# Seven products of zeros between the small products that fold the query and key weights

### Which function is being tuned?

```python
feat_proj = (feats @ fc_w + fc_b).reshape(bs, n, HEADS, dim).transpose(0, 2, 1, 3)
q = feat_proj @ q_w + q_b
k = feat_proj @ k_w + k_b
logits = q + jnp.swapaxes(k, -1, -2)
masked = logits + (1.0 - adj_mat[:, None]) * NEG
attn = jax.nn.softmax(leaky_relu(masked, 0.01), axis=-1)
out = (attn @ feat_proj).transpose(0, 2, 1, 3).reshape(bs, n, HEADS * dim)
out = out @ fp_w + fp_b + feats
```

### What was edited?

Behind each of the first seven of the eight per-head products in `fold_qk`, one more product of zeros, 128x128 by 128x512 in bf16, is issued. It writes the bank that the first `rows0` will use later. The signal to VectorE stays on the eighth small product.

```diff
                         mm = pe.matmul(out_bank[:, 2 * h:2 * h + 2], fcwT[:, h, :], qkw, start=True, stop=True)
+                        if h < H0 - 1:
+                            pe.matmul(banks[bank_of[g, "rows0", ()]][:, :], zeros[:, 0:P], zeros[:, :], start=True, stop=True)
                     mm.then_inc(sig.qk_folded, 1)
```

### Where does the old version spend its time?

The page is one execution under the profiler, slowest core; times in us unless marked ns, Lnnn a source line. Parts: engine busy times, 40 slices in busy tenths (PEclk is TensorE's granted clock), DMA queues, the critical chain, the costliest instruction groups (busy, mean ns, idle before and its releaser), DMA issues.

```text
span 134.1 us, 2700 instructions; the slowest of 8 cores (131.5 to 134.1 us)
## 1 busy us (share of the span) xinstructions
PE 122.3 (91%) x787; PEld 91.5 (68%) x787; DVE 114.7 (86%) x387; ACT 92.0 (69%) x223; POOL 53.4 (40%) x95
## 2 busy tenths in 40 slices
PE   6999999999999999999999999999998897888710
PEld 2389564679579975999898978777686754645210
DVE  6736279997999999999999989589789997999991
ACT  4002279999999889969832596765699678999300
POOL 2000408406003892095076276914341634182341
PEclk9995599999999999999999999999999999999985
DMA  4699971000000000000000000000000000001012
GB/s 128 178 287 232 329 234 45 5 0 0 2 0 5 0 0 0 7 0 2 0 5 0 0 0 0 10 0 0 0 0 0 0 5 0 0 0 39 7 39 78
DMA packets 4574, 5.49 MB, mean 41 GB/s; under 512 B 336, under 2 KB 3920, under 8 KB 4560
## 3 DMA queue, kind: packets, MB, share of 16 engines
q1 hardware_dynamic: 4560, 5.32, 13.8%
HBM read 4.79 MB, written 0.52 MB: 40 GB/s over the span
## 4 chain that ended last, share of the span: by engine, by line
PE 79%; DVE 8%; ACT 7%; issue 3%; POOLq 1%; DVEq 0%; POOL 0%; ACTq 0%
PE bank L538 22%; PE bank L525 11%; PE bank L550 6%; PE bank L577 5%; DVE Wt L960 3%; ACT Wt L725 3%; PE bank L486 3%; PE bank L650 3%; PE bank L508 3%; PE bank L622 3%; PE bank L568 3%; PE bank L594 3%; PE bank L456 3%; PE bank L559 3%; PE bank L475 2%
## 5 line engine op out<-in xcount | busy, mean ns | idle before, releaser
L725 ACT ACTIVATE Wt<-bank,minus_E,E 128x256 f32<-128x256 f32 x96 | 46.1, 578 | 0.4 <-PE bank L508 0.2
L960 DVE SCALAR_TENSOR_TENSOR Wt<-Wt,E,limit 128x256 f32<-128x256 f32 x96 | 44.3, 524 | 0.1
L538 PE MATMUL bank<-G,Wt 128*128 128x129 f32 x256 | 31.8, 276 | 0.0
L538 PEld LDWEIGHTS bank<-G,Wt 128*128 128x128 f32 x256 | 30.3, 191 | 1.6 <-issue 1.1
L525 PE MATMUL bank<-Wp,xT 128*128 128x512 f32 x32 | 16.8, 624 | 0.0
L982 DVE SCALAR_TENSOR_TENSOR zsum<-bank,rden,zsum 128x128 f32<-128x128 f32 x56 | 15.5, 343 | 0.3
L1159 POOL TENSOR_TENSOR row_R<-row_R 40x256 f32<-40x256 f32 (+1 forms) x6 | 4.7, 787 | 18.6 <-ACT row_R L697 18.6
L681 ACT COPY G<-bank 128x512 f32<-128x512 f32 x16 | 9.4, 602 | 2.1 <-PE bank L525 2.0
L508 PE MATMUL bank<-row_R,select 72*128 72x256 bf16 x48 | 9.1, 277 | 0.7 <-POOL row_R L1162 0.6
L622 PE MATMUL bank<-Wt,V 128*64 128x256 f32 x64 | 9.2, 390 | 0.2 <-DVE Wt L960 0.2
L1127 POOL TENSOR_TENSOR x_twice<-zsum,x_twice 128x256 f32<-128x256 f32 x3 | 3.1, 1030 | 14.6 <-ACT zsum L742 14.6
(11 more groups left out here) (143 smaller groups left out, 239.7 us busy)
## 6 DMA issues: line engine op xcount, KB each, us to landing
adjT<-adjT SPq DMA_DIRECT2D x4, 256.0 KB, 10.0
late_sb<-late SPq DMA_DIRECT2D x1, 833.0 KB, 12.2
rows_sb<-row_pack SPq DMA_DIRECT2D x1, 704.0 KB, 10.4
xT<-xT SPq DMA_DIRECT2D x4, 128.0 KB, 6.9
fpw_sb<-fpw SPq DMA_DIRECT2D x1, 512.0 KB, 7.1
x_in<-x SPq DMA_DIRECT2D x4, 128.0 KB, 11.3
out<-x SPq DMA_DIRECT2D x4, 128.0 KB, 1.8
fold_sb<-fold SPq DMA_DIRECT2D x1, 320.0 KB, 3.4
```

What stands on the lines that cost most here:

```text
L538: mm = pe.matmul(out_bank[:, k:k + GV], Wt[p][:, m, h, n * P:(n + 1) * P], G[p][:, m, h, :], start=m == 0, stop=m == NB - 1)
L725: nc.scalar.activation(weight_buffer[s][p][:, m, h, :], bank(g, f"spread{s}", c)[:, k * N:(k + 1) * N], ACT.Relu, scale=E[s][p][:, m, h:h ...
L960: nc.vector.scalar_tensor_tensor(out=w, in0=w, scalar=E2[s][p][:, m, h:h + 1], in1=limit[g][:, m, :], op0=ALU.add, op1=ALU.min).then_inc(s ...
```

### How fast was the old version?

| | |
|---|---|
| time, median of 3 runs | 135.87 us (135.84 to 135.87) |
| time of the profiled execution | 135.84 us |
| its spans, cores 0 to 7 | 133.8, 131.5, 132.0, 134.1, 131.7, 131.9, 131.8, 131.6 us |
| granted TensorE clock, cores 0 to 7 | 0.967, 0.971, 0.972, 0.957, 0.972, 0.972, 0.971, 0.971 |
| slowest core (3): PE busy | 122.3 us (91%) |
| DVE, ACT, POOL busy | 114.7, 92.0, 53.4 us |
| chain that ended last | PE 79%, DVE 8%, ACT 7%, issue 3% |

### Faster or slower?

Change in run time: -1.5%.

With the seven products of zeros the kernel takes 133.89 us (median of 4 runs, 133.72 to 133.95) against 135.86 us of the kernel before on the same chip. The ratio is 0.9851, 95% interval [0.9836, 0.9867]: 1.5% faster. The profiled execution took 133.72 us; its spans run from 130.7 to 131.9 us (before 131.5 to 134.1) and the mean granted clocks from 0.985 to 0.991 (before 0.957 to 0.972).

The account below looks back on a forecast made before the run. TensorE was taken to set the pace about 6 to 10 us into the span. From 135.87 us, adding 1.5 for the zeros and taking off 3.1 for the held clock gave about 134.3 us, range 133.5 to 136.9.

Parts of the forecast that it names:

- The gain: Core 3, behind the small products: the clock holds at 2.4 GHz, saving about 3.1 us of work.
- half-clock stretch of 6.8 us: Core 3, from the end of 9.00:10.50 through most of 15.00:17.00: 1.2 GHz, costing up to 3.4 us of work.
- small waits: Waits inside core 3's half-clock stretch, for which the forecast lowered the lost work from up to 3.4 to about 3.1 us.
- The cost: Query and key weight folding: seven zero products of 0.22 us add 1.5 us, all on the chain.
- may give back a little: Among the zero products: weight loads hidden behind them may return a little of the 1.5 us; no size given.
- the loss reaches the end nearly whole: Core 3 against core 1: fourth rows product 2.7 us later, span end 2.6 us later, so early loss persists.
- the slowest core sets the gain: Whole span: the slowest core is the one with the long slow stretch, 6.8 us at half clock on core 3.
- the tiny products together with the short wait for the folded weights: Query and key weight folding and the wait after it: behind both, core 3's clock falls to 1.2 GHz.
- The way to the other side: Zeros do not suffice, or one core's clock falls before the rows product: 137.4 or about 136 us; slower given 0.24.

### Why was the prediction right, and where its sum was off?

**The main cause of the measured outcome** is TensorE's clock. Before, on the slowest core, it fell to 1.2 GHz soon after the small products that fold the query and key weights and stayed there from about 10 to 17 us; the way from that fold to the fourth graph's rows product took 17.27 us. With the zeros among them the clock stays at 2.4 GHz, and the same way takes 14.16 us: 3.11 us won for a fold that is 0.97 us longer, 2.14 net, and the spans of the slowest cores differ by 2.2. That it is the streamed columns is shown by two kernels that reach the next step within 0.02 us of each other: with seven zero products of 256 columns the clock held on all eight cores and the kernel took 133.16 us; with seven of 2 columns it fell on seven of eight and the kernel took 136.26. The other executions agree: of the two-column kernel's 80 cores in ten executions 78 show a mean granted clock of 0.973 or less, and of the 96 cores with 256 or 512 columns none shows less than 0.982.

**The gain, forecast at about 3.1 us for the slowest core**, measured 3.11. It had been read as half of the half-clock stretch of 6.8 us (0.57 + 4.5 + 1.76; the rounded terms in the sum would give 6.9), less 0.3 for small waits. The stretch is in the rows; the 0.3 had no row, and that it came out so closely is in part luck. What the chain shows is that the work did not take quite twice as long at half clock: one half of the value weights 2.01 us against 1.09, the offset products 0.43 against 0.27.

**The cost, forecast at 7 x 0.22 = 1.5 us, was mis-sized**: the zeros cost 0.91 us, and 0.97 on the slowest core, whose first small product ran 0.07 us longer. The length of a zero product, 0.24 us in the chain, was nearly right; that it adds all of this was not. Before, a small product took 0.235 us, and weight loads filled that time: those of the sixteen passes were busy for 1.86 of the 1.88 us. A zero product lets the next load run beside it, and the small product shrinks to 0.12. The prediction named this ("may give back a little") but put no number on it. The Trainium skill has this overlap in "TensorE: Matmul & The Clock Gate", section "Step-by-step: what each phase is for": the weights of the next tile load while the current product runs. The trace agrees: the load for the next small product starts with the zero product, at 7.20 us. With all seven behind the last small product, where no f32 weight load stands between them, they cost 1.53 us, nearly the forecast number. That term is why 134.3 us was forecast and 133.89 measured: 135.87 + 0.97 - 3.11 is 133.73.

**That the loss reaches the end nearly whole** held: from the fourth rows product to the end of the span it is 108.3 us on the slowest core of all five kernels, the one before, the changed one and those with 2 columns, with 256 and with the zeros behind. One reading behind this step was off: the fourth rows product of the slowest core was put 2.7 us behind that of core 1, with a start from the chain set against one from the timeline. In the timeline both ways it is 25.60 against 23.06, 2.54 us, of which 1.0 is the later start of the small products.

**That the slowest core sets the gain** held: core 1, with only the short slow stretch, won 0.7 us net between its first small product and the fourth rows product, the slowest core with the long stretch 2.1, and the time of the kernel follows the second.

**The forecast blamed the tiny products together with the short wait for the folded weights.** The wait is still there after the change: the weight load of the rows product idles 0.53 us for VectorE both before and after, on core 3, and the clock holds beside it. TensorE's products idle only 0.03 us in it, as two older zero products fill it. So this wait alone does not bring the fall; whether it helped before, beside the tiny products, was not tried.

**The way to the other side**, that the zeros do not suffice or that the clock falls once later on some core, did not come: no core of the changed kernel shows less than 1.00 from 6 to 25 us. It did come with zero products of 2 columns: the fold was 0.17 us longer for them and on the slowest core another 0.2 for a slower first small product, and nothing was saved.

### What carries over to other kernels?

A run of products with only a few columns can keep TensorE busy in the record, and its clock can fall all the same, as it did here behind sixteen passes of two columns; the loss appears afterwards, in products that take up to nearly twice as long (2.01 against 1.09 us here), so look at the granted clock stretch by stretch and on every core, the slowest first. Filling such a run with products of zeros pays when the loss behind it lies on the chain, and the zeros should be no longer than what hides behind the weight loads beside them: here 256 columns held the clock as well as 512 and left 0.6 us less on the chain, and the kernel took 133.16 instead of 133.89 us. Nothing between 2 and 256 columns was run. To tell a clock effect from a delay, run the same fillers with two columns, and look at every execution's cores, not at one trace.

### What did the runs show of the hardware that was not expected?

- The clock fell while TensorE had no gap worth the name. Before, on core 3, PE was busy for 3.00 of 3.00 us in 6.00:9.00 and 1.47 of 1.50 in 9.00:10.50, and the clock fell within the latter. It goes from one level to the other within 0.05 us: cut finer, the column reads 1.00 up to 9.90 us and 0.50 from 9.95, so values between are means over a stretch that holds a change. The Trainium skill's "TensorE: Matmul & The Clock Gate", section "What's actually happening", has the same two levels, 1.2 and 2.4 GHz. The trace agrees: one half of the value weights takes 2.01 us where the column reads 0.50 and 1.09 where it reads 1.00.
- Cores with the same instructions differ. Before, the slow stretch ended near 11 us on core 1 and near 17 on core 3; with seven zero products of two columns core 7 had none at all. In these two traces, 16 cores, the order follows the time at which the small products begin in the timeline: at 5.28 us no slow stretch; from 5.52 to 5.99 one that ends by 12.1; from 6.16 to 6.54 one that ends between 15.8 and 17.3. Whether the start decides this was not tried. The kernel before differs from execution to execution too: in the 13 beside the experiments 22 of 104 cores show a mean clock of 0.981 or more, but in every one at least one core shows 0.969 or less, and the kernel's time is that of its slowest core.
- At the head of the kernel the zero products take 0.43 us each on core 3, about twice the 0.22 that they take later, though the clock column reads 1.00 in both places. So the column alone does not tell how fast TensorE runs at the head; the lengths of the products do. Core 3's twelve products of zeros at the head took 4.02 and 1.28 us in the chain against 3.64 and 0.65 on core 1, and its small products began 1.0 us later. This is the spread between cores that is left: after the change the small products begin at 5.43 to 6.61 us, and from there to the end of the span it is 125.2 to 125.3 us on all eight cores.
